# A two-layer gated block on one core: the next layer's weights turned between a layer's last products, a copy signalled earlier, and two small products moved behind a larger one

## What was changed

Four things are moved or added, and nothing is taken out of the computation.

1. `a.xt_turned` is a new semaphore. PE turns the input first, signals it, and only then waits for what the context's transposes need (in layer one ACT's normalising, in layer two the transfer). ACT's copy to `a.tT` waits for the new semaphore; the wait for `a.turned` moves to the copy to `a.kT`.
2. `setup` of layer two is called inside `shared_late` of layer one, between `back` of the last but one and of the last chunk. Ahead of it stands a wait for the last gated product, because the transposes write that product's bank. PE's wait for the copied weights moves to the head of layer two's attention, and the wait for DVE's last results to the first L1048, the first product that writes their bank.
3. ACT runs an Exp on one column (`exp_first`, read by nobody) right behind the weights' copies.
4. `ranks` stands behind the back product that follows the first chunk of group 1, in both layers.

```diff
--- before.py
+++ after.py
@@ -205,6 +205,7 @@
         bt_c, ba_c, bq_c, bk_c, gt_c, ga_c = (vec.rearrange("p k r -> p r k")[:, r] for r in range(VECTORS))
         b1_c = f.take(KD)
         wqbk, qbias, c0 = f.take(KD), f.take(KD), f.take(1)
+        exp_first = f.take(1)
         bqbk = f.take(KD)
         gates_raw, tanh_g = f.take(4), f.take(4)
         route_w = [f.take(KD, E), f.take(KD, E)]
@@ -294,6 +295,7 @@
             a.normed = both_layers("a_normed", l, NB)
             a.xt_ready = both_layers("a_xt_ready", l, NB)
             a.xb_ready = both_layers("a_xb_ready", l, NB)
+            a.xt_turned = both_layers("a_xt_turned", l, NB)
             a.turned = both_layers("a_turned", l, NB)
             a.tT_ready = both_layers("a_tT_ready", l, NB)
             a.kT_ready = both_layers("a_kT_ready", l, NB)
@@ -683,6 +685,7 @@
                     for h in range(2):
                         nc.scalar.copy(a.w2T[:, 2 * h:2 * h + 2], ps[:, 1 + h, :].rearrange("p (k d) -> p k d", k=KD)
                                        ).then_inc(a.setup_act.sem, 1)
+                    nc.scalar.activation(exp_first[0:T], c0[0:T], ACT.Exp)
 
             def attention(l):
                 a = A[l.n]
@@ -694,7 +697,7 @@
                         load_expert(act, l, 4 * e, B[l.n].weights_in)
                     b = i + 2
                     if has(b):
-                        act.wait_ge(a.turned.sem, a.turned.at(b + 1))
+                        act.wait_ge(a.xt_turned.sem, a.xt_turned.at(b + 1))
                         if due(b):
                             act.wait_ge(a.q_done.sem, a.q_done.at(b))
                         nc.scalar.copy(a.tT, ps[:, 2, 0:KD * T].rearrange("p (k t) -> p k t", k=KD)
@@ -711,6 +714,7 @@
                                        ).then_inc(a.xnT_ready.sem, 1)
                     b, v = i + 2, (u + 2) % 4
                     if has(b):
+                        act.wait_ge(a.turned.sem, a.turned.at(b + 1))
                         if due(b - 1):
                             act.wait_ge(a.scores_done.sem, a.scores_done.at(b - 1))
                         nc.scalar.copy(a.kT[:, v % 2], ps[:, 0:KD, 0:S]).then_inc(a.kT_ready.sem, 1)
@@ -948,10 +952,11 @@
                                 ps[:, 1 + c // 2, (c % 2) * D + r * P:(c % 2) * D + (r + 1) * P],
                                 a.w2_r[:, r, c * P:(c + 1) * P], ident)
                     ins.then_inc(a.setup_pe.sem, 1)
-                    pe.wait_ge(a.setup_act.sem, a.setup_act.at(3))
 
             def attention(l):
                 a = A[l.n]
+                if l.n == 1:
+                    pe.wait_ge(a.setup_act.sem, a.setup_act.at(3))
 
                 def body(i, u):
                     b, v = i, u
@@ -982,14 +987,15 @@
                     b, v = i + 2, (u + 2) % 4
                     if has(b):
                         pe.wait_ge(a.xt_ready.sem, a.xt_ready.at(b + 1))
+                        for k in range(KD):
+                            ins = nc.tensor.transpose(ps[:, 2, k * T:(k + 1) * T], a.xt[0:T, v % 2, k * P:(k + 1) * P],
+                                                      ident[0:T, 0:T])
+                        ins.then_inc(a.xt_turned.sem, 1)
                         if l.n == 0:
                             pe.wait_ge(a.normed.sem, a.normed.at(b + 1))
                         if l.n == 1:
                             landed = a.raw_in[b % KV1]
                             pe.wait_ge(landed.sem, landed.at(32 * (b // KV1 + 1)))
-                        for k in range(KD):
-                            nc.tensor.transpose(ps[:, 2, k * T:(k + 1) * T], a.xt[0:T, v % 2, k * P:(k + 1) * P],
-                                                ident[0:T, 0:T])
                         if due(b):
                             pe.wait_ge(a.kT_ready.sem, a.kT_ready.at(b))
                         for k in range(KD):
@@ -1044,6 +1050,8 @@
                                 pe.wait_ge(a.final_read.sem, a.final_read.at(i - 1))
                             if due(b):
                                 pe.wait_ge(a.xpart_read.sem, a.xpart_read.at(b))
+                            else:
+                                pe.wait_ge(B[0].shared_read.sem, B[0].shared_read.at(NB))
                             for k in range(KD):
                                 ins = mm(ps[0:T, 7, D:2 * D], a.tT[:, k], a.w2T[:, k], start=(k == 0),
                                          stop=(k == KD - 1))
@@ -1168,11 +1176,11 @@
                 for g in range(1, l.early):
                     for c in range(l.FC):
                         chunk(l, g, c)
-                        if (g, c) == (1, 0):
-                            ranks(l)
                         if (g, c) == (l.early - 1, l.FC - 1):
                             return
                         back(l, *last)
+                        if (g, c) == (1, 0):
+                            ranks(l)
                         if (g, c) == (2, 1):
                             table(l)
                         last = (g, c)
@@ -1199,6 +1207,9 @@
                         pe.wait_ge(m.y_ready.sem, m.y_ready.at(l.tiles))
                     if c:
                         back(l, g, c - 1)
+                if l.n == 0:
+                    pe.wait_ge(m.mid_ready.sem, m.mid_ready.at(NB // GT * l.FC))
+                    setup(LAYERS[1])
                 back(l, g, l.FC - 1)
 
             def routed(l):
@@ -1284,10 +1295,8 @@
                     pe.wait_ge(m.late_in.sem, m.late_in.at(16 * DMAS[0]))
                 run_tiles(pe, l, body, 0)
 
+            setup(LAYERS[0])
             for l in LAYERS:
-                setup(l)
-                if l.n:
-                    pe.wait_ge(B[0].shared_read.sem, B[0].shared_read.at(NB))
                 attention(l)
                 shared(l)
                 routed(l)
```

## The program it belongs to

```python
# layer 0 (called layer one in the text)
x = x + tanh(g_xattn[0]) * L0_xattn(layernorm(x), ctx, mask)      # masked softmax(q k^T) v, layernorm
x = x + tanh(g_ffn[0]) * L0_ffn(layernorm(x))                     # shared F=704, top 1 of 8 experts
# layer 1 (layer two)
bf = einsum('bqd,kd->bqk', x, w1_w) + w1_b
attn = softmax(einsum('bqd,bkd->bqk', bf, ctx) / 16)
fused = concatenate([x, einsum('bqk,bkd->bqd', attn, ctx)], -1)
x = x + tanh(g_xattn[1]) * (einsum('bqf,of->bqo', fused, w2_w) + w2_b)
x = x + tanh(g_ffn[1]) * L1_ffn(x)                                # shared F=512, top 2 of 8 experts
```

## The kernel as it stood

| | |
|---|---|
| time, median of 3 runs | 849.15 us (847.15 to 849.22) |
| the profiled execution | 847.85 us |
| its span | 846.1 us |
| PE busy | 815.4 us, 96% of the span |
| DVE busy | 377.3 us, 45% |
| ACT busy | 290.7 us, 34% |
| POOL busy | 170.3 us, 20% |
| mean granted TensorE clock | 0.996 |

### One profiled run, no edit

The page is one execution under the profiler, slowest core; times in us unless marked ns, Lnnn a source line. Parts: engine busy times, 40 slices in busy tenths (PEclk is TensorE's granted clock), DMA queues, the critical chain, the costliest instruction groups (busy, mean ns, idle before and its releaser), DMA issues.

```text
span 846.1 us, 12672 instructions
## 1 busy us (share of the span) xinstructions
PE 815.4 (96%) x3840; PEld 576.5 (68%) x3840; DVE 377.3 (45%) x1417; ACT 290.7 (34%) x689; POOL 170.3 (20%) x201
## 2 busy tenths in 40 slices
PE   7999999999999999999989999999999999999996
PEld 6777786666676766766668888865656666666653
DVE  3789988472222222222356666559421112112117
ACT  2677775331122222222134555532122222222220
POOL 4111101222012222211101111022213333332310
PEclk9999999999999999999999999999999999999999
DMA  7467568202100101010275473500101111111118
GB/s 199 117 191 198 181 189 310 94 0 104 31 26 29 35 26 38 26 32 13 78 194 195 161 243 131 172 24 1 31 23 41 50 44 45 50 44 43 45 36 251
DMA packets 51515, 79.15 MB, mean 94 GB/s; under 512 B 8086, under 2 KB 34204, under 8 KB 51452
## 3 DMA queue, kind: packets, MB, share of 16 engines
q1 hardware_dynamic: 25936, 37.91, 15.0%
q10 hardware_dynamic: 19612, 24.92, 9.0%
q0 software_dynamic: 5904, 15.51, 6.2%
HBM read 65.44 MB, written 12.88 MB: 93 GB/s over the span
## 4 chain that ended last, share of the span: by engine, by line
PE 74%; DVE 5%; DMA 2%; issue 1%; ACT 1%; SPq 0%; DVEq 0%; POOLq 0%; ACTq 0%
PE ps L1243 26%; PE ps L1265 14%; PE ps L1127 7%; PE ps L1157 6%; PE ps L1276 4%; PE ps L967 2%; PE ps L1087 2%; PE ps L1019 2%; PE ps L1048 2%; PE ps L1054 2%; PE ps L1219 1%; PE ps L1010 1%; DMA work<-returned 1%; PE ps L997 1%; PE ps L1095 1%
## 5 line engine op out<-in xcount | busy, mean ns | idle before, releaser
L1243 PE MATMUL ps<-expert_weights,work 128*128 x280 | 126.1, 593 | 0.3 <-issue 0.3
L1243 PE MATMUL ps<-expert_weights,layer_constants 128*128 x336 | 103.1, 460 | 0.4 <-issue 0.4
L1243 PEld LDWEIGHTS ps<-expert_weights,work 128*128 128x128 f32 x280 | 50.5, 190 | 50.8 <-issue 50.8
L1243 PEld LDWEIGHTS ps<-expert_weights,layer_constants 128*128 128x128 f32 x336 | 62.2, 190 | 31.9 <-issue 0.7
L1773 DVE TENSOR_TENSOR work<-work,ps 128x512 f32<-128x512 f32 x35 | 24.1, 687 | 131.5 <-PE ps L1243 131.5
L1265 PEld LDWEIGHTS ps<-expert_weights,work 128*128 128x128 f32 x280 | 53.1, 190 | 22.7 <-issue 17.3
L1265 PE MATMUL ps<-expert_weights,work 128*128 x280 | 66.2, 379 | 0.8 <-ACT work L869 0.8
L1858 POOL TENSOR_TENSOR x_stream<-x_stream,layer_constants 112x256 f32<-112x256 f32 x32 | 25.0, 780 | 196.5 <-DVE expert_weights L1435 185.8
L1915 POOL DMA_INDIRECT returned<-work,ints x35 | 34.5, 987 | 137.0 <-PE ps L1219 117.0
L1265 PE MATMUL ps<-expert_weights,xn_turned 128*128 x252 | 61.9, 387 | 0.0
L869 ACT COPY work<-ps 128x512 f32<-128x512 f32 x35 | 20.5, 586 | 107.1 <-PE ps L1276 107.1
(11 more groups left out here) (320 smaller groups left out, 1436.0 us busy)
## 6 DMA issues: line engine op xcount, KB each, us to landing
expert_weights<-in_L_ffn_W_dram ACTq DMA_DIRECT2D x24, 512.0 KB, 5.0
work<-in_ctx_dram SPq DMA_DIRECT2D x32, 336.0 KB
expert_weights<-in_L_ffn_w_eDF_dram ACTq DMA_DIRECT2D x8, 704.0 KB, 5.3
expert_weights<-in_L_ffn_w_eDF_dram SPq DMA_DIRECT2D x8, 704.0 KB, 8.9
xn_rows<-expert_weights ACTq DMA_DIRECT2D x32, 112.0 KB, 2.9
work<-returned SPq DMA_DIRECT2D x16, 224.0 KB, 5.1
expert_weights<-mask_rows SPq DMA_DIRECT2D x16, 164.1 KB, 3.8
expert_weights<-in_L_ffn_w_eFD_dram ACTq DMA_DIRECT2D x4, 640.0 KB, 7.4
```

Source lines behind the costliest of these rows:

```text
L1243: ins = mm(ps[:, 2 * half + h, 0:l.FH], m.gT[:, u % 2, k], w.rearrange("p a f -> p (a f)"), start=(k == 0), stop=(k == KD - 1))
```

## On the chip

Faster: a run takes 0.55% less time than it did.

The changed kernel takes **843.83 us** (median of 4 executions, 842.52 to 844.45) beside 849.18 for the kernel before on the same chip (4 executions, 847.15 to 850.18): ratio 0.9945, 95% interval 0.9927 to 0.9962. In a later group it took 844.80 (12 executions) beside 847.89 (20): 0.9967, interval 0.9950 to 0.9984. The forecast was 844.6, with 842.3 to 847.2 around it. The profiled execution took 844.45, its span is 842.7, PE is busy for 813.1 of it (96%), and the mean granted clock is 0.994.

The account below looks back on a forecast made before the run. TensorE, busy nearly all the span, was taken as the bound. Terms -2.95 - 1.4 + 0.9 - 0.8 = -4.25 us gave 843.6 from the profiled 847.85 and 844.9 from the median 849.15; forecast 844.6, range 842.3 to 847.2.

Parts of the forecast that it names:

- Start of layer one, -1.4: Start of layer one's attention: turned input signalled sooner removes PE's holes, -1.4 us (bounds 0 and -1.9).
- The rival that the start gives nothing: Start of layer one: DVE's chain or a transfer sets the first iterations, no gain there, 846.0 us; chance 0.12.
- another stretch near 0.5 in the clock column: Granted clock, anywhere in the profile: another stretch near 0.5 would show the prediction wrong.
- Layer two's weights, Exp and signal, -2.95: Change of layers: PE's holes of 3.75 us go, less a new one of 0.8, -2.95 us (bounds -1.7 and -3.75).
- What is late for it: Change of layers: DVE's result rows and SP's context loads move 1.47 us later, covered by DVE's 3.00 wait and loaded contexts.
- The table switch holds ACT longer than its row: Layer change, ahead of ACT's first copy of the turned input: a second 1.28 us, 845.9 us; chance 0.04.
- Ranks in layer one, +0.9: Layer one's rank products: eight passes put in front delay DVE's results, partly offset by a faster copy, +0.9 us (+0.8 to +1.8).
- Ranks in layer two, -0.8: Layer two's rank products: PE gains some 2.3 us, only DVE's 0.99 less a little comes through, -0.8 (0 to -0.99).
- less a little as POOL's products fall on other DVE rows: Layer two's ranks: overlap with POOL's products takes a little off DVE's 0.99 us gain, leaving 0.8.
- The clock falls at a new place: Layer two, hole before group 2's first back product grows to 2.0 us, half-rate passes cost 1.5 more, 846.1; chance 0.22.
- The copy collides with the transposes: Attention rounds: early copy reads PSUM while PE writes neighbouring banks, 0.43 us in some 24 rounds, 854.9; chance 0.04.
- the 0.79: Chance given to a time below 846.6 us: forecast, extra gain and two thirds of the clock, start and table cases' 0.38.

Follow-up runs that it names:

- Experiment 3: Changed kernel with ACT's copy of the turned input waiting for the old signal `a.turned` again: 847.14 us (ratio 0.9993).
- experiments 4: Changed kernel without the small first Exp: 846.34 us; with it moved behind the first copy of a turned context in layer two: 844.18 us (0.9963).
- experiment 8: Changed kernel with ranks moved in layer two alone, Exp later, results among selections, plus 12 filler transposes at the start: 838.15 us; also routed-row loads earlier: 837.49.
- experiment 6: Changed kernel with POOL's four gated products of layer two's group 1 cut to 16 of 448 columns: 841.83 us (one execution).

## Review

### Why the prediction was right

The time was right, and the mechanism in three of four terms: one was right in size, two were off by a third of a microsecond, and one failed. That the sum came so close is in part luck: gains 0.1 and 0.4 larger and 0.3 and 0.7 smaller than forecast leave it off by only 0.5.

- **Start of layer one, -1.4: right.** The stage is 1.5 shorter (44.15 to 42.62, second profiles) or 1.8 (first). Experiment 3 parts it into 1.11 for the signal and 0.42 for the transposes, which the prediction had as 0.40 inside the wait. The rival that the start gives nothing falls. One sign named for being wrong, another stretch near 0.5 in the clock column, did come: 28 to 34 us in the profiled execution. It doesn't refute the term, because before the change PE ran at that pace there too, with the column at 1.00 (L1054 took 2.05 and 2.02 us, and 1.11 in the next round):

```profile
34.96 1.11 PE L1054 MATMUL ps<-expert_weights,layer_constants 128*128 128x112 f32 x8 [0.53 <-ACT expert_weights L700]
```

- **Layer two's weights, Exp and signal, -2.95: right in mechanism, 0.35 too small.** The mean of the change is 3.3 shorter (141.75 to 138.43). The new hole is 0.56, not the 0.7 to 0.8 taken. "What is late for it" was worked out too briefly: that SP's context loads move 1.47 later was seen (they move 1.44), not that the routed rows stand behind them in the same queue. DVE now waits 1.5 us for those, and that wait, not ACT, decides what a further edit there can give (experiments 4 and 8).
- **The table switch holds ACT longer than its row: no.** The copies end at 432.01 and the load starts at 432.03; it ends at 433.31 and the Exp starts at 433.32. By the Trainium skill, "ScalarE: Activation LUTs", section "What ACT_TABLE_LOAD costs", a drain stands beside the load; these rows show none on either side, and the rows before the change none between load and Exp.
- **Ranks in layer one, +0.9: +1.23.** The step went as told: DVE reads the products 2.03 later after the first chunk, wins 0.82 on the copy beside POOL, and its results are 1.23 later. But PE is held before the second chunk, by DVE's copies (0.78), and from that chunk to the back product after it only 0.16 more than before. Missed was that this hole can lower the clock: 1.41 more in four of seven profiles.
- **Ranks in layer two, -0.8: failed, -0.13.** DVE's 0.99 did come through: its row behind the results starts 9.66 us after the first chunk instead of 10.61. The step that failed is "less a little as POOL's products fall on other DVE rows". Before, two of POOL's products behind the ranks held up a row of DVE, by 0.81 and 0.74 (1.10 against its neighbours' 0.29, and 1.28 against the 0.54 that the row takes undisturbed after the change); DVE, then POOL:

```profile
580.33 1.10 DVE L1648 TENSOR_TENSOR work<-work 112x128 f32<-112x128 f32 x1
...
589.90 1.28 DVE L1691 TENSOR_SCALAR work<-work 112x1120 bf16<-112x1120 bf16 x1
```

```profile
580.08 1.21 POOL L1870 TENSOR_TENSOR expert_weights<-expert_weights 128x448 f32<-128x448 f32 x1 [7.70 <-ACT expert_weights L829]
...
589.55 1.31 POOL L1870 TENSOR_TENSOR expert_weights<-expert_weights 128x448 f32<-128x448 f32 x1 [2.87 <-ACT expert_weights L829]
```

  Now three do, by 0.78, 0.78 and 0.81 (experiment 6): 0.82 of the 0.95 is lost again.
- **The clock falls at a new place: partly.** The hole was put at 2.0 and is 2.38; of the seven profiles that have it the clock fell in three, at 1.6 to 1.7 us ("behind" 20.5 instead of 18.87); one of them has the old order of the ranks, so that the change alone does not make this risk. In the profiled execution it stayed up.
- **The copy collides with the transposes: no.** The two stretches that hold most of the attention rounds take as long as before (102.7 in layer one, 121.41 in layer two).
- **The sums of the range and the chances** don't come out as written: the bounds of the four terms add up to 843.0 and 848.9, not to 842.5 and 846, and the 0.79 takes little more than half of the 0.38 from the clock, start and table cases, not two thirds.

By the table the stages give 1.5 + 3.3 + 0.1 - 1.2 = 3.7 us with the clock left aside. The two groups of times say 5.35 and 3.1 between medians; the falls that an execution has or has not, at the start (2.7 to 3.0), behind ranks one (1.4) and behind the 2.38 hole (1.65), are as large as that difference. Which of them the unprofiled executions had is not known.

### What to carry to other kernels

Moving work into a wait of one engine pays only as far as the engine that ends the wait is itself early: write down that engine's chain to its next meeting point, with what runs beside it, before counting the gain. When a queue is late by a step, list everything that stands behind it in that queue, not just the next transfer. And before moving a small product, ask whether the hole that it leaves elsewhere is new: a hole costs its length, and in some executions half the clock behind it.

### What was not expected of the hardware

- The granted clock fell from 1.00 to 0.50, the 1.2 GHz level, behind holes of PE as short as 0.78 us, and behind the same hole it fell in one execution and not in another: 0.78 (four of seven), 2.38 (three of seven), 2.04 or 2.05 (both profiles of the kernel before, not the one with the ranks put back). At the start it fell in both filled versions with no hole before it (experiment 8).
- The first stage of the same code took 39.7, 42.3 or 42.6 us by when the clock fell. The Trainium skill, "TensorE: Matmul & The Clock Gate", section "Part 1: The HAM clock gate (the "warmup" mystery)", says that the pace of the same kernel varies from run to run with where the gate stands when it begins; the profiles agree.
- At the start PE runs at the slow pace while the clock column still says 1.00: the last setup product takes 2.03 us in the changed kernel's first profile and 1.10 in its second. There the durations must be read, not the column.
- A row of DVE with seven columns took 0.94 us instead of 0.16, and ended 0.03 us after a product of POOL did: a short instruction beside a long one of POOL can be held until that one ends.
